# Four graph layers in one kernel: normalisation and one layer's weights on ScalarE, a reciprocal on columns, two rows loaded in place, and new orders of work

## The chip, the cores and the metric

The kernel runs on one core of a Trainium2 chip. The metric is device time in microseconds for one launch over the whole batch of 32 graphs. An execution under the profiler gives the trace that is read here; its own time stands in the table below.

## What is computed

There are 32 graphs of 512 nodes with 256 values a node, one adjacency matrix for all of them, and four attention layers. After each, the layer's input is added and the rows are normalised. Layer 0 of the reference holds two attentions, so the kernel has five: its "layers" 0 and 1 are the reference's layer 0 (one head each, 512 and 256 wide), its layers 2, 3 and 4 the reference's layers 1, 2 and 3 (8, 4 and 4 heads). The reference, cut:

```python
def _layernorm(x, axis=-1, eps=1e-5):
    m = jnp.mean(x, axis=axis, keepdims=True)
    v = jnp.var(x, axis=axis, keepdims=True)
    return (x - m) / jnp.sqrt(v + eps)
...
        def _gat(inp, adj_mask, W, a):
            h = jnp.matmul(inp, W)
            F_ = h.shape[-1]
            f1 = jnp.matmul(h, a[:F_, 0])
            f2 = jnp.matmul(h, a[F_:, 0])
            e = jax.nn.leaky_relu(f1[:, :, None] + f2[:, None, :], ALPHA)
            if adj_mask is not None:
                e = jnp.where(adj_mask[None, :, :] > 0, e, NEG_INF)
            att = jax.nn.softmax(e, axis=2)
            h_prime = jnp.einsum('bij,bjf->bif', att, h)
            return jax.nn.elu(h_prime)
...
    x = _layernorm(x + _L0_gnn_ref(x, adj, ...), axis=-1)
    x = _layernorm(x + _L1_gnn_ref(x, adj, adj[None], ...), axis=-1)
    x = _layernorm(x + _L2_gnn_ref(x, adj, ...), axis=-1)
    x = _layernorm(x + _L3_gnn_ref(x, adj, ...), axis=-1)
```

`_L0_gnn_ref` is mlp1, an attention without a mask, mlp2, an attention with the mask; each attention's result goes through a second elu and gets its input added. `_L1_gnn_ref` weighs the attention with a power of the adjacency and ends in a product with `W_out`. The other two are plain masked attentions with four heads.

## The kernel before

A graph's 512 nodes are four tiles of 128. Each engine has its own written list of steps (`SCHEDULE`), one iteration of an endless pipeline; the tildes ahead of a step say how many iterations behind the newest graph it works, so that up to four graphs are in work at once. `whole_iteration` lays the list out four times ahead of the loop, once as the loop's body (28 times), and three times behind it, leaving out steps whose graph doesn't exist. Engines meet in semaphores only. Nothing is reordered: the lists are the order.

There are three sets of buffers: A for layer 0, B for layers 1 and 2, C for layers 3 and 4. TensorE's results go through eight banks in turn. A layer runs thus. `h` is the product with the weights, with the score columns f1 and f2 at its end; ScalarE copies it out (`h` L958). `rows` turns the score columns into rows (TensorE), ScalarE copies them (L1008), SyncE writes them to DRAM (`fw`) and reads each row back onto all partitions (`f1`). VectorE takes the maximum of the rows (L680) and makes a diagonal of it (L683), TensorE spreads it (`score` L1166), VectorE makes the arguments (`score`), ScalarE the exponentials (`exps`). With several heads the weights take two values only, chosen by a step matrix: `products` (L830) and `rest1`, `rest2` (L837, L596) split the values into three bf16 parts, ScalarE makes the step matrix `tm` (`step`, L1056), VectorE masks it (`T`, L844) and for layers 3 and 4 takes its complement `nm` (`N`, L850), TensorE multiplies (`heads`, `heads_n`, L1203), VectorE combines and divides (`combine`, `quotient`), ScalarE makes the elu, VectorE adds it (`residual3`), and `stats`, `rstd`, `norm` normalise:

```python
                    for t in range(NT):
                        dve.tensor_scalar(out[:, t, :], ly.stage.t[:, t, :], ly.mv[:, t, 0:1], ly.rstd[:, t:t + 1],
                                          ALU.subtract, ALU.mult).then_inc(ly.norm_steps.sem, 1)
```

Layers 0 and 1 have one head. Their full weight matrix is made by VectorE (`wide_weights`, L732), for layer 1 multiplied by the mask (`mask`), and TensorE multiplies it (`wide_out`). For layer 0 the sum over the weights (`den`) comes out of a product with ones as the same 512 numbers on all partitions, and VectorE takes a reciprocal of 128x512 (L741).

The two places that the prediction speaks of most are the start of layer 3's heads (TensorE: `xT.3`, `h.3`, `rows.3`, `score.3`, `heads.3`) and the start of layer 4 (`xT.4`, which needs layer 3's `norm`).

## Time and profile before

| | us |
|---|---|
| time, median of 3 runs | 4489.43 (4486.64 to 4494.09) |
| the profiled execution's own time | 4487.84 |
| its span | 4486.3 |
| TensorE busy (matmul) | 4020.5, 90% |
| VectorE busy | 3716.9, 83% |
| ScalarE busy | 2598.4, 58% |
| GpSimd busy | 1009.6, 23% |

Busy shares are means over the span. Since the engines run fixed lists, what an operation costs is read where an engine waits for it, and the list of waits together with the timeline of one loop body tells that.

### The profile page before, as it was taken

The numbers are of one execution on the slowest core, as the hardware profiler recorded it, in microseconds if no ns is written. First come the engines' busy times: TensorE is split into PE (matmuls) and PEld (weight loads), VectorE is DVE, ScalarE is ACT, GpSimd is POOL, SyncE is SP. The second block draws the span as 40 slices with busy tenths as digits, with TensorE's granted clock in tenths as the row PEclk, the third lists the DMA queues.
The fourth block names the chain that finished last, engine by engine and source line by source line (L and its number), as shares of the span: only waits on it lengthen the run. The fifth ranks groups of instructions, "written<-read, shape, count | busy, mean of one in ns | idle before, by whom it ended". The sixth has DMA issues, their size and how long they took to land.

```text
span 4486.3 us, 125998 instructions
## 1 busy us (share of the span) xinstructions
PE 4020.5 (90%) x48676; PEld 3119.6 (70%) x48676; DVE 3716.9 (83%) x7308; ACT 2598.4 (58%) x4935; POOL 1009.6 (23%) x716
## 2 busy tenths in 40 slices
PE   6899998899899999999999999999999999999974
PEld 4677766777767677767677667777667777676763
DVE  5688888888888888888888888888888888888886
ACT  2556555656555656555666555665556565556552
POOL 0122212222222222212222212222122222222221
PEclk8999999999999999999999999999999999999987
DMA  2111111111111111111111111111112111111110
GB/s 73 44 42 49 56 42 46 58 41 49 53 44 47 54 41 54 51 42 51 51 39 58 46 42 57 46 45 56 41 46 58 41 50 53 44 46 53 40 48 29
DMA packets 108206, 215.97 MB, mean 48 GB/s; under 512 B 17824, under 2 KB 19616, under 8 KB 107744
## 3 DMA queue, kind: packets, MB, share of 16 engines
q1 hardware_dynamic: 93120, 158.25, 11.5%
q0 software_dynamic: 13824, 50.34, 3.4%
q8 instruction: 439, 7.19, 0.6%
q14 instruction: 23, 0.19, 0.0%
q10 hardware_dynamic: 800, 0.00, 0.0%
HBM read 190.58 MB, written 17.96 MB: 46 GB/s over the span
## 4 chain that ended last, share of the span: by engine, by line
PE 61%; DVE 16%; issue 10%; ACT 7%; DMA 5%; DVEq 0%; ACTq 0%; POOL 0%; SPq 0%; POOLq 0%
PE bank L1122 32%; PE bank L1203 19%; ACT tm L1056 4%; DMA f_rows<-f_dram 3%; PE bank L1231 3%; DVE tm L844 3%; PE bank L1248 3%; PE bank L1114 3%; DVE nm L850 3%; DVE regionB L830 2%; DVE regionC L837 2%; DMA f_dram<-rows 1%; ACT rows L1008 1%; DVE mx L680 1%; ACT xTB L958 1%
## 5 line engine op out<-in xcount | busy, mean ns | idle before, releaser
L1056 ACT ACTIVATE tm<-f_rows,steep 128x512 bf16<-128x512 f32 x2048 | 1291.0, 712 | 86.1 <-PE bank L1203 42.3
L1203 PE MATMUL bank<-regionC,tm 128*128 128x65 bf16 x12288 | 494.8, 203 | 187.3 <-DVE regionC L837 161.1
L1203 PEld LDWEIGHTS bank<-regionC,tm 128*128 128x128 bf16 x12288 | 463.9, 104 | 202.3 <-issue 197.0
L596 POOL TENSOR_TENSOR regionC<-regionC 128x520 bf16<-128x520 f32 x256 | 392.0, 1550 | 937.5 <-DVE regionC L837 937.5
L590 POOL TENSOR_TENSOR rstd<-ve,minus_half 128x4 f32<-128x4 f32 x128 | 142.7, 1114 | 1998.9 <-DVE ve L809 1998.9
L1203 PE MATMUL bank<-regionC,nm 128*128 128x65 bf16 x12288 | 467.2, 197 | 48.5 <-DVE nm L850 48.5
L1203 PEld LDWEIGHTS bank<-regionC,nm 128*128 128x128 bf16 x12288 | 431.5, 100 | 60.5 <-issue 32.9
L1122 PE MATMUL bank<-wx,regionA 128*128 128x256 f32 (+1 forms) x2048 | 462.5, 381 | 1.9 <-DVE wx L632 1.9
L1122 PE MATMUL bank<-regionA 128*128 128x512 f32 x1024 | 461.7, 599 | 0.0
L1203 PEld LDWEIGHTS bank<-regionB,tm 128*128 128x128 bf16 x12288 | 400.8, 97 | 50.8 <-issue 41.8
L844 DVE TENSOR_TENSOR tm<-tm,maskT 128x2048 bf16<-128x2048 bf16 x256 | 363.9, 1421 | 74.3 <-ACT tm L1056 73.7
L1122 PEld LDWEIGHTS bank<-wx,regionA 128*128 128x128 f32 x2048 | 382.5, 189 | 57.5 <-DVE wx L632 2.8
L1203 PE MATMUL bank<-regionB,tm 128*128 128x66 bf16 x12288 | 411.1, 193 | 6.0 <-DVE tm L844 3.5
L844 DVE TENSOR_TENSOR tm<-tm,priorT 128x2048 bf16<-128x2048 bf16 x256 | 339.1, 1325 | 3.7 <-ACT tm L1056 3.7
L1122 PEld LDWEIGHTS bank<-regionA 128*128 128x128 f32 x1024 | 190.5, 191 | 217.0 <-issue 217.0
L1042 ACT ACTIVATE vhC<-hpC 128x512 f32<-128x512 f32 x128 | 79.9, 624 | 446.9 <-DVE hpC L896 446.9
L850 DVE TENSOR_TENSOR nm<-maskT,tm 128x2048 bf16<-128x2048 bf16 x256 | 314.3, 1228 | 1.0
L596 POOL TENSOR_TENSOR regionB<-regionB 128x528 bf16<-128x528 f32 x128 | 236.8, 1869 | 206.0 <-DVE regionB L837 206.0
L1122 PE MATMUL bank<-wx,xTC 128*128 128x264 f32 x1024 | 249.6, 397 | 15.9 <-ACT xTC L958 15.9
L1122 PE MATMUL bank<-hB,regionB 128*128 128x259 f32 x1024 | 238.7, 385 | 4.3 <-DVE regionB L737 4.3
L680 DVE TENSOR_REDUCE mx<-rows 2x1 f32<-2x512 f32 (+2 forms) x160 | 107.8, 674 | 160.1 <-ACT rows L1008 159.1
L1122 PEld LDWEIGHTS bank<-wx,xTC 128*128 128x128 f32 x1024 | 185.9, 191 | 68.7 <-ACT xTC L958 38.8
(155 smaller groups left out, 7065.2 us busy)
## 6 DMA issues: line engine op xcount, KB each, us to landing
f_rows<-f_dram SPq DMA_DIRECT2D x576, 256.0 KB, 3.3
x_in<-in_x_dram POOLq DMA_DIRECT2D x32, 512.0 KB, 4.3
xB<-in_x_dram POOLq DMA_DIRECT2D x32, 512.0 KB, 4.4
out_dram<-tC POOLq DMA_DIRECT2D x32, 512.0 KB, 3.4
w<-in_L_gnn_mlp_w_dram SPq DMA_DIRECT2D x2, 512.0 KB, 6.8
regionC<-in_adj_dram SPq DMA_DIRECT2D x1, 1024.0 KB, 8.6
wx<-in_L_gnn_W_fc_dram SPq DMA_DIRECT2D x1, 1024.0 KB, 10.8
f_dram<-rows SPq DMA_DIRECT2D x64, 2.0 KB
```

What stands on the lines that cost most here:

```text
L590: gp.tensor_tensor(ly.rstd[:, :], ly.ve[:, :], minus_half[:, :], ALU.pow).then_inc(ly.rstd_ready.sem, 1)
L596: gp.tensor_tensor(flat(x2, t), flat(x1, t), upper(x1, t), ALU.subtract).then_inc(L[l].rest2_ready.sem, 1)
L680: ins = dve.tensor_reduce(ly.mx[0:2 * H, :], fr[l], AX.X, ALU.max)
L830: dve.tensor_tensor(x0[:, two, :, a, 0:F], h, x0[:, two, :, a, F:F + 1].broadcast_to([P, 2, H, F]), ALU.mult).then_inc(ly.product_ready.se ...
L844: dve.tensor_tensor(x, x, mask, ALU.min).then_inc(L[l].T_ready.sem, 1)
L850: dve.tensor_tensor(nm[nm_slot[job]][:, :, :].rearrange("p t n -> p (t n)"), maskT[:, :, :].rearrange("p t n -> p (t n)"), tm[tm_slot["T", ...
L1056: act.activation(tm[tm_slot[job]][:, t, :], f1_rows[f1_slot["f1", l, h]][:, :], ACT.Relu, scale=STEEP, bias=L[l].steep[:, t, h:h + 1]).the ...
L1114: last = pe.transpose(out[:, n * P:(n + 1) * P], src[:, t, k * P:(k + 1) * P], ident[:, :])
L1122: last = pe.matmul(out[:, 0:n], lhsT(k), rhs(k), start=(k == 0), stop=(k == K - 1))
L1203: last = pe.matmul(out[:, t * n:(t + 1) * n], w[:, j, t * P:(t + 1) * P], x, start=(t == 0 and j == 0 and part == 0), stop=(t == NT - 1 an ...
L1231: last = pe.matmul(out[:, 0:n].rearrange("p (h f) -> p h f", h=8), priorT[:, j, t * P:(t + 1) * P], x[:, :, 1, :], start=(part == 0 and j ...
L1248: last = pe.matmul(out[:, n * D:(n + 1) * D], Bs.xT[:, k, t * P:(t + 1) * P], woT[:, k, :], start=(k == 0), stop=(k == KD - 1))
```

## The change

1. `norm` of layers 1 to 4 moves from VectorE to ScalarE, as an Identity activation with scale rstd and bias shift = -mean * rstd. VectorE makes -mean (one operation of 128x4 in `stats`), GpSimd multiplies it by rstd (a second operation in `rstd`).
2. Layer 1's weights are made by ScalarE: relu(v * r - u), and `mask` adds u back and multiplies by the mask, in one operation of VectorE in place of the one it had.
3. `den` multiplies the other way round: four products with one column of ones put the sums on columns, VectorE's reciprocal is 128x4, four transposes (`rden`) spread it back to rows, ScalarE copies it.
4. f1 of layers 0 and 1 is loaded straight into the buffer in which it is worked on, no longer into one of the ring of rows, which grows from 3 to 4.
5. Semaphores are merged, and all five lists are written anew.

```diff
@@
-TM_RING, NM_RING, F1_RING = 4, 2, 3
+TM_RING, NM_RING, F1_RING = 4, 2, 4
...
-        wide_out.0.2 wide_out.0.3 ~oT skip.3 ~wout.0 ~wout.1 mlp2.0 mlp2.1 ~xT.3 ~h.3.0 ~h.3.1 ~h.3.2 ~h.3.3
-        ~rows.3 h.1.0 h.1.1""",
...
+        ~wout.1 mlp2.0 mlp2.1 ~xT.3 h.1.0 h.1.1 h.1.2 h.1.3 ~h.3.0 rows.1 ~h.3.1 ~h.3.2 ~h.3.3 score.1 ~rows.3
+        res.0 ~score.3""",
...
                 def f1(r, l, h):
 
                     job = ("f1", l, h)
-                    free_ring(sp, f1_freed, job, f1_users[job], r)
+                    if l == 0:
+                        if follows(r):
+                            sp.wait_ge(L[0].y_steps.sem, L[0].y_steps.upto(r, 0))
+                    elif l == 1:
+                        if follows(r):
+                            sp.wait_ge(product_done["oT",].sem, product_done["oT",].upto(r, 0))
+                    else:
+                        free_ring(sp, f1_freed, job, f1_users[job], r)
+                    out = L[l].stage.zb if l in WIDE else f1_rows[f1_slot[job]]
...
                 def rstd(r, l):
                     ly = L[l]
-                    gp.wait_ge(ly.norm_steps.sem, ly.norm_steps.upto(r, 10))
+                    gp.wait_ge(ly.norm_steps.sem, ly.norm_steps.upto(r, 11))
                     gp.tensor_tensor(ly.rstd[:, :], ly.ve[:, :], minus_half[:, :], ALU.pow).then_inc(
                         ly.rstd_ready.sem, 1)
+                    gp.wait_ge(ly.rstd_ready.sem, ly.rstd_ready.upto(r, 1))
+                    gp.tensor_tensor(ly.shift[:, :], ly.shift[:, :], ly.rstd[:, :], ALU.mult).then_inc(
+                        ly.rstd_ready.sem, 1)
...
                 def mask(r, t):
                     dve.wait_ge(L[1].pT_steps.sem, L[1].pT_steps.upto(r, t + 1))
-                    dve.tensor_tensor(Bs.pT[:, t, :], Bs.pT[:, t, :], maskT[:, t, :], ALU.mult).then_inc(masked.sem, 1)
+                    dve.scalar_tensor_tensor(out=Bs.pT[:, t, :], in0=Bs.pT[:, t, :], scalar=L[1].u[:, t, 0:1],
+                                             in1=maskT[:, t, :], op0=ALU.add, op1=ALU.mult).then_inc(masked.sem, 1)
 
                 def den(r):
                     dve.wait_ge(*is_ready(("den",), r))
-                    dve.reciprocal(A.rden[:, :], bank(("den",))[:, :]).then_inc(rden_ready.sem, 1)
+                    if follows(r):
+                        dve.wait_ge(product_done["rden",].sem, product_done["rden",].upto(r, 0))
+                    dve.reciprocal(A.rec[:, :], bank(("den",))[:, 0:NT]).then_inc(rec_ready.sem, 1)
...
+                        dve.tensor_scalar(ly.shift[:, :], ly.mv[:, :, 0], -1.0, None, ALU.mult).then_inc(done.sem, 1)
...
+                def norm(r, l):
+                    ly = L[l]
+                    out = {1: Bs.x, 2: C.x, 3: C.x, 4: C.t}[l]
+                    if l == 2:
+                        if follows(r):
+                            act.wait_ge(L[4].t_ready.sem, L[4].t_ready.upto(r, 0))
+                    act.wait_ge(ly.rstd_ready.sem, ly.rstd_ready.upto(r, 2))
+                    for t in range(NT):
+                        act.activation(out[:, t, :], ly.stage.t[:, t, :], ACT.Identity, scale=ly.rstd[:, t:t + 1],
+                                       bias=ly.shift[:, t:t + 1]).then_inc(ly.normed.sem, 1)
...
+                def wide_weights1(r, t):
+
+                    ly = L[1]
...
+                        act.wait_ge(ly.exp_ready.sem, ly.exp_ready.upto(r, 4))
+                    act.activation(Bs.pT[:, t, :], Bs.rb, ACT.Relu, scale=ly.v[:, t, 0:1],
+                                   bias=ly.nu[:, t, 0:1]).then_inc(ly.pT_steps.sem, 1)
...
                 def den(r):
-                    products(("den",), 1, lambda k: ones[:, :], lambda k: A.pT_sum, NODES,
-                             lambda k: pe.wait_ge(pT_summed.sem, pT_summed.upto(r, NT - 1)))
+
+                    out = begin(("den",))
+                    pe.wait_ge(pT_summed.sem, pT_summed.upto(r, NT - 1))
+                    for t in range(NT):
+                        last = pe.matmul(out[:, t:t + 1], A.pT_sum[:, t * P:(t + 1) * P], ones[:, 0:1],
+                                         start=True, stop=True)
+                    end(("den",), last)
+
+                def rden(r):
+
+                    out = begin(("rden",))
+                    pe.wait_ge(rec_ready.sem, rec_ready.upto(r, 1))
+                    for t in range(NT):
+                        last = pe.transpose(out[:, t * P:(t + 1) * P], A.rec[:, t:t + 1].broadcast_to([P, P]),
+                                            ident[:, :])
+                    end(("rden",), last)
```

How the lists move instructions is seen at three places. The first is TensorE from `xT.3` (the transposes of xC, stage C's input) to the first of `heads.3` (regionC, tm). Before, with a jump to the loop's start behind the first group of `h.1` (wx, xTA):

```order
L1114 MATMUL bank<-ident,xC 128x128 x8
L1122 MATMUL bank<-wx,xTC 128x264 x8
L1159 MATMUL bank<-ident,hC 8x128 x4
L1122 MATMUL bank<-wx,xTA 128x258 x4
L1166 MATMUL bank<-dg,ones 128x4
L1122 MATMUL bank<-wx,xTA 128x258 x4
L1159 MATMUL bank<-ident,hB 2x128 x4
L1203 MATMUL bank<-regionC,tm 128x65 x64
```

The same stretch in the changed kernel, with the jump behind `score.3` (the second dg, ones):

```order
L1143 MATMUL bank<-ident,xC 128x128 x8
L1151 MATMUL bank<-wx,xTA 128x258 x8
L1151 MATMUL bank<-wx,xTC 128x264 x2
L1188 MATMUL bank<-ident,hB 2x128 x4
L1151 MATMUL bank<-wx,xTC 128x264 x6
L1195 MATMUL bank<-dg,ones 128x1
L1188 MATMUL bank<-ident,hC 8x128 x4
L1143 MATMUL bank<-ident,xTA 128x128 x4
L1195 MATMUL bank<-dg,ones 128x4
L1151 MATMUL bank<-hB,regionB 128x259 x16
L1246 MATMUL bank<-regionC,tm 128x65 x32
```

All of `h.1` and `wide_out.1` (hB, regionB) now stand ahead of `heads.3`, and layer 3's products with the weights behind layer 1's. The second place is TensorE from the last of `heads.3` to `xT.4` (xC again). Before:

```order
L1203 MATMUL bank<-regionC,nm 128x65 x48
L1114 MATMUL bank<-ident,x_in 128x128 x8
L1114 MATMUL bank<-ident,xTA 128x128 x4
L1122 MATMUL bank<-hB,regionB 128x259 x4
L1114 MATMUL bank<-ident,xTA 128x128 x4
L1122 MATMUL bank<-hB,regionB 128x259 x12
L1122 MATMUL bank<-xTA,w 128x512 x8
L1114 MATMUL bank<-ident,xC 128x128 x8
```

In the changed kernel:

```order
L1246 MATMUL bank<-regionC,nm 128x65 x48
L1246 MATMUL bank<-regionC,tm 128x65 x16
L1143 MATMUL bank<-ident,x_in 128x128 x8
L1151 MATMUL bank<-xTA,w 128x512 x8
L1143 MATMUL bank<-ident,xC 128x128 x8
```

Between the heads and `xT.4` stand `xT.0` (x_in) and `mlp1` (xTA, w) alone now. The third place is ScalarE around `rows.0` (rows, 2x512), behind the copies of `h.0.3` (regionA). Before:

```order
L958 ACTIVATE regionA<-bank 128x256
L958 ACTIVATE regionA<-bank 128x258
L1008 ACTIVATE rows<-bank 2x512
L1056 ACTIVATE tm<-f_rows,steep 128x512 x16
L1024 ACTIVATE u<-u_0 128x4
```

In the changed kernel:

```order
L957 ACTIVATE regionA<-bank 128x256
L957 ACTIVATE regionA<-bank 128x258
L1084 ACTIVATE tm<-f_rows,steep 128x512 x8
L1021 ACTIVATE rows<-bank 2x512
L1084 ACTIVATE tm<-f_rows,steep 128x512 x8
```

Two of layer 2's step matrices (eight relus) have moved ahead of the copy of layer 0's rows.

## Rows read from the trace of the kernel before

**Rows 1.** Line L571 (GpSimd, load of x): duration ns, first and last start

```profile
L571 POOLq FUSED_REGOPS  x28: 42/43/48, 464.7 to 4127.3; - x28
```

**Rows 2.** Windows, one loop body: us, busy (x) PE PEld DVE ACT POOL, PEclk, DMA share, GB/s

```profile
1905.50:2040.60 135.10, 125.07 (x1522) 97.18 (x1522) 114.25 (x228) 80.87 (x154) 31.57 (x22) 0.96 0.15 48
```

**Rows 3.** Waits of TensorE in the same loop body: us, times, longest

```profile
PE bank L1203 <- DVE regionC L837: 4.4, 1, 4.4
PE bank L1166 <- issue: 1.7, 1, 1.7
PE bank L1203 <- DVE tm L844: 0.8, 1, 0.8
PE bank L1203 <- DVE nm L850: 0.7, 1, 0.7
PE bank L1248 <- ACT xTB L958: 0.7, 1, 0.7
```

**Rows 4.** Windows of 3 us around the junction, columns as in rows 2

```profile
1960.00:1963.00 3.00, 1.26 (x7) 0.81 (x6) 0.68 (x5) 0.58 (x3) 0.00 (x0) 1.00 0.22 71
1963.00:1966.00 3.00, 2.83 (x8) 1.71 (x6) 2.88 (x6) 0.94 (x5) 0.00 (x0) 0.54 0.58 195
```

**Rows 5.** Timeline of TensorE: start, us, instructions [idle before, releaser]

```profile
1958.64 1.91 PE L1122 MATMUL bank<-wx,xTA 128*128 128x258 f32 x8
1962.60 3.23 PE L1122 MATMUL bank<-wx,xTA 128*128 128x258 f32 x8
1971.46 3.68 PE L1203 MATMUL bank<-regionC,tm 128*128 128x65 bf16 x64 [4.41 <-DVE regionC L837]
1984.66 1.69 PE L1203 MATMUL bank<-regionC,nm 128*128 128x65 bf16 x48
1994.96 7.03 PE L1122 MATMUL bank<-xTA,w 128*128 128x512 f32 x16
2001.83 1.04 PE L1114 MATMUL bank<-ident,xC 128*128 128x128 f32 x8
```

**Rows 6.** Groups by line: count, busy us, mean ns of one, idle before

```profile
L1122 PE MATMUL bank<-hpA,ones 128*128 128x512 f32 x64 | 36.1, 647 | 6.4 <-POOL hpA L606 6.4
L837 DVE TENSOR_TENSOR regionC<-regionC 128x1040 f32<-128x1040 f32 x128 | 164.5, 1285 | 0.0
L830 DVE TENSOR_TENSOR regionC<-hC,regionC 128x512 f32<-128x512 f32 x256 | 159.8, 688 | 7.7 <-ACT regionC L1025 0.6
L680 DVE TENSOR_REDUCE mx<-rows 2x1 f32<-2x512 f32 (+2 forms) x160 | 107.8, 674 | 160.1 <-ACT rows L1008 159.1
L1008 ACT ACTIVATE rows<-bank 2x512 f32<-2x512 f32 (+2 forms) x160 | 93.9, 587 | 66.1 <-PE bank L1159 63.8
L741 DVE RECIPROCAL zbA<-bank 128x512 f32<-128x512 f32 x32 | 107.3, 3352 | 1.0 <-PE bank L1122 1.0
L958 ACT ACTIVATE hC<-bank 128x264 f32<-128x264 f32 x256 | 100.5, 392 | 103.2 <-PE bank L1122 103.2
L1047 ACT ACTIVATE vhB<-vhB,neg_one 128x512 f32<-128x512 f32 x64 | 46.3, 724 | 2.1
L1044 ACT ACTIVATE vhB<-vhB 128x512 f32<-128x512 f32 x64 | 40.4, 632 | 2.0
L1122 PEld LDWEIGHTS bank<-hpA,ones 128*128 128x128 f32 x64 | 9.8, 193 | 6.8 <-DVE wx L632 6.8
L563 POOL MEMSET minus_half<- 128x4 f32 x1 | 0.1, 102 | 0.0
```

**Rows 7.** Timeline of GpSimd: the powers of layer 2 and layer 3

```profile
1949.27 1.02 POOL L590 TENSOR_TENSOR rstd<-ve,minus_half 128x4 f32<-128x4 f32 x1 [31.61 <-DVE ve L809]
...
1998.28 1.42 POOL L590 TENSOR_TENSOR rstd<-ve,minus_half 128x4 f32<-128x4 f32 x1 [22.19 <-DVE ve L809]
```

**Rows 8.** The chain in order of time: layer 4's rows to DRAM and back

```profile
2009.18 1.37 DMA f_dram<-rows
2010.57 3.10 DMA f_rows<-f_dram
```

More of the change, by code:

```diff
@@ L38 @@
     "tensor": """
-        ~~score.3 ~h.1.2 ~h.1.3 ~rows.1 ~~heads.3.0.0 ~~heads.3.1.0 ~score.1 ~~heads_n.3.0.0 ~~heads.3.2.0
-        ~~heads_n.3.0.1 ~~heads_n.3.1.0 ~~heads_n.3.1.1 ~~heads.3.0.1 ~~heads.3.1.1 ~~heads_n.3.2.0
-        ~~heads.3.3.0 ~~heads_n.3.2.1 ~~heads.3.2.1 ~~heads.3.3.1 ~~heads_n.3.3.0 ~~heads_n.3.3.1 ~~skip.0
-        xT.0 ~res.0 ~wide_out.1.0 ~res.1 ~wide_out.1.1 ~wide_out.1.2 ~wide_out.1.3 mlp1.0 mlp1.1 mlp1.2 mlp1.3
-        ~~xT.4 ~~h.4.0 ~~h.4.1 ~~h.4.2 ~~h.4.3 ~xT.2 ~skip.2 ~~rows.4 ~h.2.0 ~h.2.1 ~h.2.2 ~~score.4 ~h.2.3
@@ L76 @@
[L76 to L82 removed]
+        ~wide_out.1.0 ~wide_out.1.1 ~wide_out.1.2 ~wide_out.1.3 ~~heads.3.0.0 ~~heads_n.3.0.0 ~~heads_n.3.0.1
@@ new lines @@
+        ~~heads.3.1.0 ~~heads.3.0.1 ~res.1 ~~heads_n.3.1.0 ~~heads.3.2.0 ~~heads_n.3.1.1 ~~heads_n.3.2.0
+        ~~heads_n.3.2.1 ~~heads.3.1.1 ~~heads.3.2.1 ~~heads.3.3.0 ~~heads_n.3.3.0 ~~heads_n.3.3.1
+        ~~heads.3.3.1 xT.0 mlp1.0 mlp1.1 mlp1.2 mlp1.3 ~~xT.4 ~~h.4.0 ~~h.4.1 ~~h.4.2 ~~h.4.3 ~xT.2 ~~rows.4
+        ~h.2.0 ~h.2.1 ~~score.4 ~h.2.2 ~h.2.3 h.0.0 ~rows.2 h.0.1 h.0.2 ~score.2 h.0.3 ~~heads_n.4.0.0
+        ~~heads.4.0.0 ~~heads.4.0.1 ~~heads_n.4.0.1 rows.0 ~~heads_n.4.1.0 ~~heads_n.4.1.1 score.0
@@ L168, in build_program @@
                 per_kind[kind] = number[job] + 1
-    f1_jobs = [("f1", *at) for _, engine, step, at in steps if engine == "sync" and step == "f1"]
-    behind_of.update({("f1", *at): behind for behind, engine, step, at in steps if step == "f1"})
+    f1_jobs = [("f1", *at) for _, engine, step, at in steps if engine == "sync" and step == "f1" and at[0] in MULTI]
+    behind_of.update({("f1", *at): behind for behind, engine, step, at in steps if step == "f1" and at[0] in MULTI})
     def ring(users, n):
@@ L982, in mlp1 @@
                     relu(("mlp1", c), r, A.oT[:, c, :], mlp1_ready, b1[:, c:c + 1])
+                def rden(r):
+                    copy(("rden",), r, A.rden[:, :], rden_ready)
                 def mlp2(r, c):
@@ L1253, in skip @@
                     pass
-                return {"skip": skip, "xT": xT, "mlp1": mlp1, "h": h, "rows": rows, "score": score, "den": den,
+                return {"skip": skip, "xT": xT, "mlp1": mlp1, "h": h, "rows": rows, "score": score, "den": den, "rden": rden,
                         "wide_out": wide_out, "mlp2": mlp2, "res": res, "heads": heads, "heads_n": heads_n, "all_v": all_v,
```

182 lines of the change are left out of this document (88 added, 94 removed).

## The prediction

> **What bounds the kernel now.** Start with the span in the table: 4486.3 us, with 1.5 us around it, since the profiled execution took 4487.84; the median of the three runs is 4489.43, 0.04% away, so the sum below is made against 4487.8. Next comes the period. GpSimd's register step ahead of the load of x runs 28 times inside the loop, from 464.7 to 4127.3 [rows 1]: 27 periods of 135.65 us. One execution is thus 28 equal loop bodies with three iterations before and two and a half behind that work at nearly the same pace. I count a change of one period 31 times.
>
> Third comes what one period is made of. From 1905.5 to 2040.6 TensorE is busy 125.07 of 135.1 us, VectorE 114.25 and ScalarE 80.87 [rows 2]. TensorE sets the pace and is idle 10.0 us. Who ends these waits [rows 3]: the split copy of layer 3's values on VectorE (L837) 4.4, "issue" 1.7, the masked step matrices (L844) and their complements (L850) 0.8 and 0.7, the copy of layer 2's transposed output (xTB) 0.7; small pieces make the rest. So more than half sits at one place, the **junction**: after xT.3, until heads.3 can begin. There is a second loss there. The granted clock is 0.54 (1.2 of 2.4 GHz in most of it) in 1963:1966, after a window in which TensorE was busy 1.26 of 3 us [rows 4]. Eight passes 258 columns wide take 3.23 us there against 1.91 just before, and 64 head products take 3.68, 0.057 each, where 48 later ones take 1.69, 0.035 each [rows 5]. I put the half-speed loss at 1.3 + 1.6 + 0.75 for the score and nm products behind = 3.65 us. The junction costs 7.4 idle + 3.65 slow = 11.0 us in each period. The 1.7 us of "issue" stand at score.3, the first TensorE instruction of a loop body: the jump back.
>
> **The change, part by part.**
>
> *Work taken from VectorE.* The reciprocal of 3.35 us [rows 6] shrinks to one on 128x4, sixteen norms go to ScalarE, and so do layer 1's four weights; each norm gets one small operation for shift instead. TensorE waits little for VectorE outside the junction: 0.8 + 0.7 [rows 3]. That relief is worth at most those 1.5 us.
>
> *TensorE's own work.* den was two passes of 0.65 [rows 6], overlapped by a third. It becomes eight one-column passes, each with a full weight load, 0.193 at most [rows 6], 0.13 if it runs like the eight transposes of xT.4 (1.04 in all [rows 5]): 1.0 to 1.5. rden adds four transposes, 0.5. Sum +0.7 (0.5 to 1.1).
>
> *ScalarE's prices.* Four norms of 128x256 with scale and bias per partition: no such row. A 264-column copy takes 0.392; a bias pointer costs 0.724 - 0.632 = 0.09 [rows 6]. Two pointers: 0.57, of which about 0.1 overlaps, so 4 take 2.0; bounds 1.4 (no pointer cost) and 2.4. *GpSimd's second multiply* on 128x4: bounds 0.10 (memset of 128x4) and 1.42 (the power) [rows 6, 7]; I take 0.3, since the power is the costly function.
> The Trainium skill (ScalarE: Activation LUTs, What ACT_TABLE_LOAD costs) gives 186 ns plus 0.833 per column and 93 for each pointer; by it a norm would take 0.585, four 2.06, which moves the sum by 0.06; for the bias pointer the trace agrees (0.724 - 0.632), and no row of before shows a scale pointer.
>
> *The junction in the new order.* TensorE now runs h.1, one tile of h.3, rows.1, three tiles of h.3, score.1, rows.3, res.0, score.3 and then wide_out.1. Count from the end of rows.1. h.3 ends at 2.9; its last copy lets rows.3 start at 3.4 (0.2 idle), done 3.95; res.0 until 4.4; the copy of the rows (0.59), the maximum (0.67) [rows 6] and the diagonal (0.2) let score.3 start at 5.7 (1.3 idle). VectorE then does score, two products of 0.69 and the first split copy (1.29) [rows 6]: 3.5 us behind score.3's start, 9.2, in the same steps as before; then mask.0 (0.69). wide_out.1 starts at 10.0: 4.0 idle. Each later mask comes 0.6 apart, 0.5 more. f1's round trip, 1.37 + 3.10 from the copy of the rows [rows 8], ends at 5.2 and is covered. The jump back (1.7) falls inside the 4.0 and is free. Idle 6.0, and the slow clock stays: nearest row 3.65, but the work is 2 us earlier resumed and partly paced by masks, I take 2.0. The junction: 8.0 against 11.0, **-3.0**. wide_out.1 (7 us) then covers the rest of layer 3's preparation.
>
> *Layer 3 into layer 4.* In exchange, behind heads.3 only xT.0 and mlp1 are left to cover the road to xT.4: 0.9 + 6.9 = 7.8, where before there were 15.5 (from 1986.3 to 2001.83 [rows 5]) with no wait. The road, from the end of the last head: combine 0.5; quotient 0.9; the two elus, behind the copies of xT.0 on ScalarE, until 4.2; residual, statistics, residual, statistics 2.7: 6.9; aggregate, ve and shift 0.7: 7.6; power 1.02 to 1.42 [rows 7], 8.9; multiply 0.3, 9.2; norm.3 2.0: 11.2. Against 7.8 (+0.3 for mlp1's wait on the copy) TensorE waits 3.1. Bounds 2.2 (norms 1.4, multiply 0.1) and 4.8. The clock may then drop again: nothing, or 1.3 as behind the junction's first gap; I take 0.6. Term **+4.0**.
>
> *rows.0 behind two step matrices.* ScalarE did rows.0 ahead of sixteen relus; now eight relus of 0.63 start distance stand in front of it. They end 5.0 us behind h.0.3's copy; the copy of the rows, maximum and diagonal take 1.6 more, so score.0 can start 7.1 us after h.0.3's products, and the head products in front of it on TensorE last 4.9. Wait 2.2; 0.5 more where heads.2.0.1 wants GpSimd's third part (two 2 us operations behind the second split copy). The 1.5 of L844 and L850 before disappear in these: **+1.2**.
>
> *The end of layer 2.* wide_out.0.3 is put behind oT, which hides the copy xTB: **-0.7**. norm.2 is longer by 1.0 (2.0 + 0.3 + 0.1 less 1.4): mlp2 covers all but 0.2: **+0.2**.
>
> Sum per period: -3.0 + 4.0 + 1.2 - 0.7 + 0.2 + 0.7 = **+2.4 us**. 31 times 2.4 = 74: 4487.8 + 74 = **4562 us**, 1.7% slower.
>
> **The rivals.**
>
> *Faster: VectorE runs ahead.* If the road from heads.3 to xT.4 and the one to score.0 fit under their cover, because VectorE with less work is never late, 4.0 + 2.7 us go away: 2.4 - 6.7 = -4.3 per period, 4355. Half of that is 4450. For it: before, all of layer 4's stretch runs nearly without idle time. Against it: the road is serial and over three engines; each step is priced alone, no queueing in it. It decides when the road is under 8.8 us, which is 2.4 less than I add up. 0.25.
>
> *Same: the terms cancel.* With norms at 1.4 (-0.6), full clock behind xT.4's wait (-0.6) and 1.2 of the junction's 2.0 us of slow clock gone, 2.4 is used up: 4488. For it: each is within its bounds. Against: all three have to fall together. 0.08.
>
> *Slower still: the clock.* Three waits over 2 us in a period instead of one or two. If the clock halves behind each of xT.4's and score.0's waits as at the junction (3.65 there), 2 to 4 us are added: 2.4 + 2.5 = 4.9, 4640. For it: 1.7 us of idle time plus small gaps were followed by 0.54 [rows 4]. Against: both waits stand between dense stretches. 0.18.
> The Trainium skill (TensorE: Matmul & The Clock Gate, HAM oscillation) says that idle gaps send the array back to half speed and that it must earn full speed again each time, which speaks against this change.
>
> **How the numbers follow.** Forecast 0.49 (its own range 4505 to 4610), slower still 0.18, same 0.08, faster 0.25. A measurement of this kernel tells a change from none at about 0.2%, 9 us. The forecast and the clock rival together make slower 0.67. The range leaves out one in ten on each side: above 4640, and below 4430, where the faster rival would have to be more than half true.
>
> **What would show it.** In the changed kernel's profile: a period near 138; TensorE's wait ahead of the products of hB and regionB (wide_out.1) near 4 us and none at the jump; a wait of about 3 us ahead of the transposes of xC in layer 4, ended by ScalarE's norm; about 2 us at score.0, ended by VectorE's diagonal; norms of 0.5 to 0.6 us; GpSimd's multiply below 0.5; no wait at the product with woT. I am wrong if xT.4's wait is under 1 us, or if wide_out.1 starts within 2 us of score.3.

## The result and the profile after

The changed kernel takes **4633.42 us** (median of 4 runs, 4632.11 to 4636.44) against 4491.76 (4 runs, 4486.64 to 4496.3): ratio 1.0312, 95% interval 1.0297 to 1.0326. It is slower, on the forecast side and inside the wide range of 4430 to 4640, but by 142 us where I had 74. That is above the forecast's own range (4505 to 4610) and next to the 4640 of the rival "slower still".

The page of the kernel after, span and busy times (columns as in the table ahead of the prediction):

```profile
span 4630.5 us, 127492 instructions
PE 4119.7 (89%) x48996; PEld 3169.7 (68%) x48996; DVE 3342.3 (72%) x6796; ACT 2953.2 (64%) x5639; POOL 1001.8 (22%) x844
```

VectorE lost 375 us of work and ScalarE gained 355, as the change says. The span rose all the same, and TensorE is busy 99 us longer. The change's own products explain 18 of them: den 34.3 and rden 19.9 us, where den took 36.1 [rows 6]. For the rest it works more of the time at the low clock, 0.935 granted in the mean over the span against 0.952 before.

First the period, which answers to [rows 1, 2]. A period runs from one of GpSimd's loads of x to the next. These are two of them in the kernel after, with the columns of [rows 2]:

```profile
2146.40:2288.20 141.80, 130.60 (x1531) 100.08 (x1530) 102.56 (x212) 91.91 (x177) 31.25 (x27) 0.93 0.14 46
2288.20:2426.10 137.90, 126.49 (x1531) 97.36 (x1530) 103.16 (x212) 91.92 (x177) 31.26 (x27) 0.95 0.15 47
```

There are two kinds of period, 15 short ones of 137.6 to 137.9 and 11 long ones of 141.3 to 142.2 us (one more takes 140.1), with a mean of 139.43 over the 27 from 473.64 to 4238.38. They come in a fixed order: long, short, short, long, short. The difference between the two shown, 3.9 us, is busy time of TensorE (130.60 against 126.49, with the same 1531 instructions) at a lower granted clock (0.93 against 0.95). Before, the mean was 135.65. In the spans, 4630.5 - 4486.3 = 144.2: the 28 loop bodies, from the first store to the loop's last (3797.7 before, 3903.15 after), carry 105.5, which is 3.77 each; the fill ahead of them carries 18.0 and the drain 20.7.

TensorE's waits in the short period, 2288.2 to 2426.1 (us, times, longest); they answer to [rows 3]:

```profile
PE bank L1151 <- DVE regionB L743: 4.4, 3, 3.9
PE bank L1195 <- DVE dg L698: 3.1, 2, 1.8
PE bank L1151 <- DVE hpB L793: 2.2, 1, 2.2
PE bank L1246 <- DVE nm L849: 0.6, 1, 0.6
PE bank L1202 <- DVE vhB L881: 0.6, 1, 0.6
```

And the places in TensorE's timeline (start, us, instructions, idle before and who ended it), which answer to [rows 5]. Behind them stand the long period's and the short period's wide_out.0.0, and mlp1 with xT.4 of a later short period.

```profile
2316.57 0.35 PE L1195 MATMUL bank<-dg,ones 8*128 8x4 f32 x2 [1.29 <-DVE dg L698]
2320.82 1.23 PE L1151 MATMUL bank<-hB,regionB 128*128 128x259 f32 x2 [3.90 <-DVE regionB L743]
2323.74 8.02 PE L1151 MATMUL bank<-hB,regionB 128*128 128x259 f32 x28 [0.23 <-DVE regionB L743]
...
2347.42 8.82 PE L1151 MATMUL bank<-xTA,w 128*128 128x512 f32 x16 [2.17 <-DVE hpB L793]
2356.19 1.09 PE L1143 MATMUL bank<-ident,xC 128*128 128x128 f32 x8
...
2388.61 0.38 PE L1195 MATMUL bank<-dg,ones 2*128 2x1 f32 x2 [1.81 <-DVE dg L698]
```

```profile
2271.38 5.38 PE L1151 MATMUL bank<-regionA 128*128 128x512 f32 x8
...
2410.97 3.68 PE L1151 MATMUL bank<-regionA 128*128 128x512 f32 x8
...
2485.03 7.13 PE L1151 MATMUL bank<-xTA,w 128*128 128x512 f32 x16 [2.16 <-DVE hpB L793]
2493.78 1.09 PE L1143 MATMUL bank<-ident,xC 128*128 128x128 f32 x8 [1.63 <-ACT xC L1011]
```

The reader sees: score.3 1.29 us late and wide_out.1 3.90 late (1.3 and 4.0 in the forecast); wide_out.1 from 2320.82 to the next product at 2331.59, 10.8 us for what takes 7.2 at the full clock; a wait at mlp1 (hpB, L793) and none at the transposes of xC; score.0 1.81 late. In five of the periods mlp1 runs at the full clock (7.13 us against 8.82), and then the transposes of xC do wait, 1.63 us for ScalarE's norm. The prices that the trace of before could not show, from the groups of the kernel after (count, busy us, mean ns, idle before):

```profile
L1011 ACT ACTIVATE xC<-tC,shift,rstd 128x256 f32<-128x256 f32 x128 | 66.5, 591 | 33.1 <-POOL shift L605 33.1
L1055 ACT ACTIVATE regionB<-hpB,nu,v 128x512 f32<-128x512 f32 x128 | 93.7, 802 | 1.3
L605 POOL TENSOR_TENSOR shift<-shift,rstd 128x4 f32<-128x4 f32 x128 | 25.9, 202 | 10.0
L602 POOL TENSOR_TENSOR rstd<-ve,minus_half 128x4 f32<-128x4 f32 x128 | 156.9, 1226 | 1754.8 <-DVE shift L819 1754.8
L1202 PE MATMUL bank<-ones,hpA 128*128 128x1 f32 x256 | 34.3, 255 | 30.4 <-DVE vhB L881 23.8 <-POOL hpA L621 6.6
L1211 PE MATMUL bank<-ident,recA 128*128 128x128 f32 x128 | 19.9, 278 | 0.0
```

### The profile page after: what moved, and what is told of

It is laid out like the page before. It is cut to its first block and busy times, and to the rows that moved or that the text cites. A ratio compares the mean times of both kernels' runs of the same rounds, so it can differ in the third digit from the quotient of the medians.

```text
span 4630.5 us, 127492 instructions
## 1 busy us (share of the span) xinstructions
PE 4119.7 (89%) x48996; PEld 3169.7 (68%) x48996; DVE 3342.3 (72%) x6796; ACT 2953.2 (64%) x5639; POOL 1001.8 (22%) x844
## 3 DMA queue, kind: packets, MB, share of 16 engines
q8 instruction: 413, 6.77, 0.6%
## 5 line engine op out<-in xcount | busy, mean ns | idle before, releaser
L1151 PE MATMUL bank<-regionA 128*128 128x512 f32 x1024 | 480.6, 619 | 0.0
L1246 PE MATMUL bank<-regionC,nm 128*128 128x65 bf16 x12288 | 443.5, 195 | 27.2 <-DVE nm L849 27.2
L1151 PE MATMUL bank<-hB,regionB 128*128 128x259 f32 x1024 | 340.8, 494 | 140.4 <-DVE regionB L743 140.4
L1246 PE MATMUL bank<-regionC,tm 128*128 128x65 bf16 x12288 | 452.9, 196 | 8.8 <-DVE tm L843 8.8
L1246 PE MATMUL bank<-regionB,tm 128*128 128x66 bf16 x12288 | 433.3, 195 | 9.7 <-DVE tm L843 4.2
L1246 PEld LDWEIGHTS bank<-regionC,tm 128*128 128x128 bf16 x12288 | 426.6, 99 | 14.5 <-DVE tm L843 8.9
L1151 PEld LDWEIGHTS bank<-hB,regionB 128*128 128x128 f32 x1024 | 239.5, 245 | 231.6 <-DVE regionB L743 175.8
L1151 PE MATMUL bank<-xTA,w 128*128 128x512 f32 x512 | 274.7, 698 | 70.1 <-DVE hpB L793 68.8
L843 DVE TENSOR_TENSOR tm<-tm,priorT 128x2048 bf16<-128x2048 bf16 x256 | 311.6, 1226 | 4.9 <-ACT tm L1084 4.9
L611 POOL TENSOR_TENSOR regionB<-regionB 128x528 bf16<-128x528 f32 x128 | 201.1, 1599 | 290.4 <-DVE regionB L836 290.4
```

Source lines behind the costliest of these rows:

```text
L611: gp.tensor_tensor(flat(x2, t), flat(x1, t), upper(x1, t), ALU.subtract).then_inc(L[l].rest2_ready.sem, 1)
L843: dve.tensor_tensor(x, x, mask, ALU.min).then_inc(L[l].T_ready.sem, 1)
L1151: last = pe.matmul(out[:, 0:n], lhsT(k), rhs(k), start=(k == 0), stop=(k == K - 1))
L1246: last = pe.matmul(out[:, t * n:(t + 1) * n], w[:, j, t * P:(t + 1) * P], x, start=(t == 0 and j == 0 and part == 0), stop=(t == NT - 1 an ...
```

## The experiments

Each ratio is against the kernel before, run on the same chip in the same session. Between sessions the median of the kernel before moved from 4482.68 to 4491.76 us, so a difference between changed kernels of different sessions is good to some 9 us. "Old lists" are the engines' lists of the kernel before, "new lists" those of the change. A "bank turn" is a step's use of the next of TensorE's eight result banks.

### Operations or lists

**All operations of the change in the old lists.** The edit is the list table. The new steps had to be given places, so "old lists" holds for all other steps, with two exceptions: rden takes the bank turn of skip.1 on TensorE, and divide.0 stands five combines later on VectorE. In short:

```
-        ~wide_weights.1.0 ... ~~norm.3 ... ~norm.1 ... ~norm.2 ... ~~norm.4 ~score.3.0     (vector)
+        ~h.1.1 ~~~norm.4 ~~exps.3 ... ~exps.1 ~wide_weights1.0 ... ~~norm.3 ~~xT.4          (scalar)
+        ~norm.1 ~~h.4.2 ... ~step.2.7 rden ... mlp2.0 ~norm.2 ~xT.3                         (scalar)
```

> All operations of the change (norms and layer 1's weights on ScalarE, reciprocal on columns, rows loaded in place, ring of 4), but in the lists of before; the new steps stand where the old ones stood or at the next place where ScalarE was idle, and rden takes the place of an unused bank turn. Theory 'order': the loss of 142 us sits in the new lists; this one stays within 1% of the kernel before, 4450 to 4530 us, with the junction at about 11 us lost per period as before and no wait over 1 us at score.0. Rival 'operations': the longer road through GpSimd and ScalarE and the eight weight loads of den cost it wherever they stand; then it is over 4590 us.

Measured: 4579.3, ratio 1.0208 (1.0191 to 1.0225): the operations, in these places, cost 93 us and the new lists 54 more. It lies between the ranges of both theories, so neither had all of it. Three of TensorE's waits over its whole span (in all, times, longest):

```profile
PE bank L1247 <- DVE regionC L837: 195.4, 32, 9.1
PE bank L1144 <- ACT xC L1012: 61.0, 63, 11.6
PE bank L1144 <- ACT xB L1012: 26.7, 32, 4.2
```

The waits for xC and xB, which ScalarE has normalised, have grown: 1.0 us at xT.4, 0.2 at xT.3 and 0.7 at xT.2 in a period. Before, TensorE waited for these two buffers four times in the whole span, 24.7 us in all.

**All but the normalisations, in the old lists** (norm.1 to norm.4 back on VectorE, no shift, no second step on GpSimd):

```
-                    for t in range(NT):
-                        act.activation(out[:, t, :], ly.stage.t[:, t, :], ACT.Identity, scale=ly.rstd[:, t:t + 1],
-                                       bias=ly.shift[:, t:t + 1]).then_inc(ly.normed.sem, 1)
+                    for t in range(NT):
+                        dve.tensor_scalar(out[:, t, :], ly.stage.t[:, t, :], ly.mv[:, t, 0:1], ly.rstd[:, t:t + 1],
+                                          ALU.subtract, ALU.mult).then_inc(ly.normed.sem, 1)
```

> All operations of the change but one in the lists of before: the normalisations stay on VectorE (layer 1's weights on ScalarE, layer 0's reciprocal on columns, rows of layers 0 and 1 in place). The version with the normalisations on ScalarE as well took 4579, 93 us more than before. Theory N (the normalisations carry the loss: GpSimd's second step of 0.4 us, the shift and four products of ScalarE of 2.06 us against VectorE's, on the roads to xT.3, xT.4 and rows.3, some 3 us in a period): 4490 to 4510 here, within 0.5% of before. Theory O (den's and rden's passes, 0.7 us of TensorE in a period, and the weights on ScalarE ahead of elu.1 carry it): 4550 to 4575 here, nearly all of the 93 stays.

Measured: **4420.76**, ratio 0.9854 (0.9838 to 0.9871). The direction is theory N's, the size is beyond it: the normalisations, in the places that they have above, cost 158 us, and what is left of the change makes the kernel 65 us faster than before. Its periods are 133.1 us in the mean, those of the version above 138.0.

**Only the reciprocal on columns and the rows in place:**

> Of the change only layer 0's reciprocal on columns (8 small passes for den, 4 transposes for rden, a copy on ScalarE) and the rows of layers 0 and 1 landing in place, in the lists of before; normalisations and layer 1's weights stay on VectorE. By the prediction's sum the TensorE work is 0.7 us in a period, 22 us in all, if nothing hides it: 4505 to 4515. If the 2.6 us that VectorE wins by the shorter reciprocal shorten its road to the next wait, 4480 or less. The difference to the kernel with the weights on ScalarE as well prices the weights: VectorE loses 4 operations and ScalarE gains 4 of 0.8 us; theory: no more than 10 us either way; rival: their 3.2 us stand ahead of elu.3 and cost 1 us in a period, 30 us.

Measured: 4432.84, ratio 0.988 (0.9863 to 0.9896). So most of the gain, 53 of 65, comes with this small part, and moving layer 1's weights to ScalarE is worth 12 more. The expectation put a gain down to VectorE's shorter reciprocal. But TensorE's waits for VectorE did not shrink: the one at heads.3 grew, from 161.1 to 188.4 us over the span. What went is the 1.7 us of "issue"; the section on fillers comes back to it.

**The new lists with the normalisations on VectorE:**

> The changed kernel with its new lists, but the normalisations back on VectorE, each right behind its statistics (norm.4 at the end of the list). In the lists of before, taking the normalisations off ScalarE was worth 158 us (4579 to 4421). Theory N (the normalisations alone carry the loss, the lists add a fixed 54): about 4475 here, within 0.5% of before. Rival L (the new lists were laid out for the normalisations on ScalarE, their VectorE order leaves no room for the wait on GpSimd's power behind stats.2 and stats.1): VectorE stands 1.3 us and more at norm.2, norm.1 and norm.4 ahead of what is due, and the time stays at 4600 or more.

Measured: 4668.44, ratio 1.0406 (1.0389 to 1.0424), in the range of rival L. TensorE's waits in one period, 2014.3 to 2154.3:

```profile
PE bank L1147 <- DVE regionB L740: 4.4, 3, 3.9
PE bank L1191 <- DVE dg L695: 3.1, 2, 1.8
PE bank L1147 <- DVE hpB L790: 2.2, 1, 2.2
PE bank L1139 <- DVE hpB L902: 1.4, 1, 1.4
```

The first three are the waits of the changed kernel to a tenth of a microsecond, whoever normalises. They belong to the lists. The fourth is new: VectorE does norm.4 (1.46 us) right ahead of layer 2's last combine and quotients and is 1.4 us late with them. Only this wait is of the kind that rival L named. Four medians in a square:

| us | norms on VectorE | norms on ScalarE |
|---|---|---|
| old lists | 4421 | 4579 |
| new lists | 4668 | 4633 |

The two halves of the change are not additive. In the old lists ScalarE's normalisations cost 158; in the new ones they gain 35. The new lists cost 248 by themselves and 54 where ScalarE normalises. Each of the four differences is above the 9 us by which sessions differ. None is a price of the operation alone: the next pair of runs shows how much of the 158 is the place.

### Which normalisation, and its place

**norm.4 alone on ScalarE,** between h.1.1 and exps.3, and **the same norm.4 behind wide_weights1.3:**

```
-        ~h.1.0 ~h.1.1 ~~~norm.4 ~~exps.3 ... ~wide_weights1.2 ~wide_weights1.3
+        ~h.1.0 ~h.1.1 ~~exps.3 ... ~wide_weights1.2 ~wide_weights1.3 ~~~norm.4
```

> The fast version of the old lists (reciprocal on columns, weights on ScalarE, rows in place; 4421) with one normalisation, norm.4, on ScalarE between h.1.1 and exps.3; the other three on VectorE. All four on ScalarE cost 158 us, 4.7 in a period, by the timeline: 1.0 at xT.4 (norm.3), 0.7 at xT.2 (norm.1), 0.2 at xT.3 (norm.2), 0.5 at rows.1 (norm.4 ahead of exps.3 and rows.1), and 1.5 of half clock behind these waits. Theory: norm.4 alone costs its share at rows.1 and the clock behind it, 0.5 to 1.3 in a period, and frees VectorE at the head of layer 3, so 4430 to 4460. Rival: norm.4 is the one that brings the half clock back at rows.1, and 4500 or more comes out; or VectorE's 1.3 us saved at the junction shorten heads.3's wait of 5.8 and 4390 comes out.

> As the kernel with norm.4 alone on ScalarE (4476, 55 us above the same kernel with norm.4 on VectorE), but norm.4 stands behind wide_weights1.3 on ScalarE, where that engine is idle for 5.85 us ahead of elu.3.0, and no longer between h.1.1 and exps.3. Theory P (the place, not the operation, costs: 2.06 us of ScalarE ahead of exps.3, the row's landing and step.3.0 delay VectorE's masks and heads.3 by 1.0 us in a period, with the slow clock behind it): the 55 us go, and as VectorE was idle for 2.5 us behind norm.4 its shorter list wins nothing: 4415 to 4430. Rival: the longer road over GpSimd's second step and the shift (0.4 + 0.16 us), or the half clock from another cause, carries part of the 55, and 4440 or more stays.

Measured: 4476.11, ratio 0.9974 (0.9965 to 0.9984), above my range for it; then 4421.05, ratio 0.9855 (0.9838 to 0.9871). The same four instructions cost 55 us in one place and nothing in another. ScalarE's timeline of the first, two of TensorE's waits over its span, and the same two of the second:

```profile
1956.10 2.06 ACT L1025 ACTIVATE tC<-tC,shift,rstd 128x256 f32<-128x256 f32 x4
...
1958.38 0.63 ACT L971 ACTIVATE hB<-bank 128x258 f32<-128x258 f32 x2
```

```profile
PE bank L1260 <- DVE regionC L850: 196.0, 32, 9.1
PE bank L1202 <- ACT hB L971: 32.3, 33, 1.0
```

```profile
PE bank L1260 <- DVE regionC L850: 187.9, 32, 8.9
PE bank L1202 <- ACT hB L971: 16.2, 33, 0.6
```

norm.4 stands for 2.06 us ahead of layer 3's exponentials and of ScalarE's last two copies of layer 1's h (hB). So rows.1 on TensorE, which needs these copies, waits 1.0 us in every period where it waits 0.5 without it: 16 us over the span. heads.3 waits 6.78 in place of 5.78 in nine of the periods, but 5.7 to 5.9 or 4.8 in the others: 8 us over the span. And TensorE is busy 27 us longer than in the version with norm.4 on VectorE (4007.0 against 3979.8) with the same 48996 instructions, at a granted clock of 0.953 against 0.962. Together these are 51 of the 55 us. On VectorE norm.4 had been free: that engine then waits 2.5 us for hC anyway. If the shares add, norm.4's is 55 of the 158, and norm.1 to norm.3 carry 103 together, which I did not split. In the timeline their waits are the 1.0, 0.7 and 0.2 us above; whether other places would free them as well was not tried.

### Three edits of the changed kernel

**rows.0 earlier on ScalarE:** `~step.2.0 rows.0 ~step.2.1` in place of `~step.2.0 ~step.2.1 rows.0`.

> The changed kernel with one word of ScalarE's list moved: rows.0 stands between layer 2's first two step matrices, no longer behind both. The wait of TensorE at score.0 is 1.8 us in every period, and in some 40% of the periods the clock is at half behind it, which makes them 4 us longer. Theory 'the wait drops the clock': the wait falls under 0.5 us, the long periods vanish, and 27 to 31 periods win 1.8 + 0.4 x 4 = 3.4 us each: about 4530 us. Rival 'the long periods come from elsewhere (den's wait)': 1.8 us a period alone, about 4578 us, with periods of 4 us more still there.

Measured: 4646.79, ratio 1.0359 (1.0342 to 1.0376), 13 us slower than the change. Waits over the span:

```profile
PE bank L1246 <- DVE nm L849: 100.8, 34, 12.5
PE bank L1195 <- DVE dg L698: 70.4, 67, 8.5
```

score.0's wait went (dg 120.0 before this edit, 70.4 now) and came back one step on: nm 27.2 before, 100.8 now. The expected gain of 100 us did not come. The long periods stayed (141.4 to 142.3), so score.0's own wait is not needed for them. nm now comes 2.81 us late in every period; in the long ones the 48 products behind it take 2.82 us, in the others 1.67 to 1.73. The wait is the same in both kinds, so its length does not tell them apart, in this kernel as in the changed one, where score.0 is 1.8 us late in every period.

**Bank 7 freed earlier:** residual1.1.1 ahead of quotient.3.0 and quotient.3.1 on VectorE.

> The changed kernel with one step of VectorE's list moved: residual1.1.1, which empties the bank of res.1 that mlp1.0 needs, stands ahead of the two quotients of layer 3 and no longer behind them. In the changed kernel TensorE waits 2.2 us at mlp1.0 for it and none at xT.4. Theory 'the road to xT.4 binds, the bank only hides it': the wait at mlp1.0 falls under 0.6 us and one of 1.5 to 3 us appears at xT.4, ended by ScalarE's norm; the time stays within 20 us of 4633. Rival 'the bank alone was the loss': no wait at xT.4, 2 us a period and the slow clock behind it won, 4560 us or less.

Measured: 4698.24, ratio 1.0473 (1.0455 to 1.049), 65 us slower than the change, where the theory had it within 20.

```profile
PE bank L1143 <- ACT xC L1011: 146.2, 33, 12.9
...
PE bank L1151 <- DVE hpB L793: 14.0, 29, 4.1
```

The wait at mlp1 fell from 68.8 to 14.0 us, and the one at xT.4, 37.6 in the changed kernel, rose to 146.2. The road from heads.3 to xT.4 binds, as forecast; the wait for the bank only stands in front of it, and what was moved ahead of the quotients made the road longer. The five periods with 1.63 us at xT.4 in the changed kernel say the same: where mlp1 is faster, TensorE waits for the norm.

**A filler at the junction:** 16 products of the identity into wide_out.1.0's bank ahead of the real ones.

> The changed kernel with 16 products of the identity with itself (32 passes of 128 columns, about 3.6 us) put into the bank of wide_out.1's first tile before its real products, in the 3.9 us in which TensorE waits for layer 1's masks. Nothing else is changed, and the real products overwrite them. Theory 'clock': wide_out.1, 10.2 to 11.2 us from first to last product now, takes 7.5 to 8, so a period is 3 us shorter and the run about 4540 us. Rival 'the products are slow for another reason (masks, banks)': no change, or 0.3 us a period longer because the filler runs over: 4633 to 4645 us.

Measured: 4651.22, ratio 1.0364 (1.0347 to 1.0382). TensorE's timeline:

```profile
2186.51 1.15 PE L1223 MATMUL bank<-ident 128*128 128x128 f32 x8 [0.44 <-issue]
2190.15 5.07 PE L1223 MATMUL bank<-ident 128*128 128x128 f32 x24 [2.49 <-issue]
2195.05 7.16 PE L1151 MATMUL bank<-hB,regionB 128*128 128x259 f32 x32
2202.05 1.20 PE L1250 MATMUL bank<-regionC,tm 128*128 128x65 bf16 x32
```

wide_out.1 does run at the full clock now, 7.16 for 32 passes, so it was the clock that made it slow. But the filler itself runs at the low one (5.07 / 24 = 0.21 a pass, granted clock 0.50) behind a stall of 2.49 us that nothing in the profile ends, and in this body it ends late by more than it saves: from score.3 (2185.72) to heads.3 (2202.05) it is 16.3 us, where it is 15.0 in the body shown above (2316.57 to 2331.59). The kernel is 18 us slower than the change. The filler is the first thing behind this kernel's jump; the next section comes to that stall.

### Fillers ahead of heads.3, in the old lists

The edit, ahead of the wait for T.3.0, with 14 or 22 products:

```
+                        if (l, h) == (3, 0):
+                            out = begin(("T", 3, 0))
+                            for _ in range(14):
+                                pe.matmul(out[:, 0:P], ident[:, :], ident[:, :], start=True, stop=True)
```

> The kernel before with 14 products of the identity (28 passes) into the bank of T.3.0 while TensorE waits there for layer 3's rows (4.4 us in a period), so that it isn't idle before heads.3. Theory C (the idle time brings the half clock, and work in it keeps the full clock): the heads of layer 3 run at the full clock, and some 2.3 to 3 us in a period go: about 4415, faster than either kernel. Rival: the filler itself runs at the half clock (107 ns a pass, 3.0 us) and the clock rises no earlier than it did with the real products, as at the junction of the changed kernel, or the filler ends later than the rows come: 4480 to 4510, no change.

> The fast version of the old lists (4421, TensorE waits 5.8 us for layer 3's rows and then works 3.65 us at the half clock) with 14 products of the identity, 28 passes, in the bank of T.3.0 ahead of heads.3. In the kernel before these 28 passes took 62 us off the time: the stall of 1.7 us and the half clock at rows.1 went, but heads.3 still began at the half clock (3.63 for 64 passes). In this version that first stretch is gone already. Theory S (the filler's gain and the change's gain are the same 3 us in a period): 4415 to 4425, no gain over 4421. Rival C (the idle time before heads.3 brings the half clock there, and less of it keeps the clock): heads.3's 64 passes fall from 3.65 to 2.3 and 4370 to 4390 comes out.

> As the kernel with 14 products, but 22 (44 passes, about 5.2 us at 0.117 a pass, of a wait of 5.8), so that TensorE is idle for only some 0.6 us ahead of heads.3. Rival C's strongest case: heads.3 begins at the full clock, 64 passes in 2.3 us instead of 3.65, nm 1.2, and the time falls by 1.3 to 2 us in a period, to 4360 to 4385. Theory S (the clock falls there whatever fills the wait, as it fell after 28 passes in the kernel before): 4415 to 4425; if the filler itself runs at the half clock, it ends 2 to 4 us after the rows and 4480 or more comes out.

Below, "the fast version" is the one of 4420.76, with all but the normalisations in the old lists. Measured: before with 14: 4423.48, ratio 0.9862 (0.9845 to 0.9878). The fast version with 14: 4474.61, 0.9977 (0.9967 to 0.9987), **slower** by 54 us; with 22: 4422.82, 0.9859 (0.9842 to 0.9875), no change. Neither theory foresaw a filler that costs 54 us when it is small and nothing when it is larger. The timelines tell. First TensorE in the kernel before with 14 products, then in the fast version with 14, then with 22:

```profile
1940.84 3.29 PE L1215 MATMUL bank<-ident 128*128 128x128 f32 x28
1946.78 3.63 PE L1203 MATMUL bank<-regionC,tm 128*128 128x65 bf16 x64 [2.65 <-DVE regionC L837]
```

```profile
1954.95 0.38 PE L1192 MATMUL bank<-dg,ones 8*128 8x4 f32 x2 [1.71 <-issue]
1955.26 3.43 PE L1148 MATMUL bank<-wx,xTA 128*128 128x258 f32 x8
```

```profile
1935.37 0.38 PE L1192 MATMUL bank<-dg,ones 8*128 8x4 f32 x2
1938.61 5.08 PE L1255 MATMUL bank<-ident 128*128 128x128 f32 x44
1944.54 2.31 PE L1243 MATMUL bank<-regionC,tm 128*128 128x65 bf16 x64 [0.86 <-DVE regionC L844]
```

With 14 products in the kernel before, heads.3 still begins at the low clock (3.63 for 64 passes): the gain is not where theory C put it. It lies ahead of the filler, at score.3, the first TensorE instruction of a loop body. There the kernel before has a stall that it shares with the second of these and with no other kernel in the old lists. The kernel before (timeline, TensorE's waits over the whole span, and the row of the instruction queue: packets, MB, share), and then the fast version without filler:

```profile
1962.29 0.37 PE L1166 MATMUL bank<-dg,ones 8*128 8x4 f32 x2 [1.74 <-issue]
PE bank L1166 <- issue: 51.1, 27, 2.3
q8 instruction: 439, 7.19, 0.6%
```

```profile
1938.52 0.38 PE L1192 MATMUL bank<-dg,ones 8*128 8x4 f32 x2
1938.83 2.01 PE L1148 MATMUL bank<-wx,xTA 128*128 128x258 f32 x8
q8 instruction: 413, 6.77, 0.6%
```

The stall comes 27 times, once for each jump back of 28 bodies, 51 us in all. In 19 of them the eight passes behind it run low, 2.63 to 3.69 us (3.23 in [rows 5]) against 2.01, and rows.1 a little: some 26 us more. Of these 77 us a longer wait for layer 3's rows without the stall (188.4 us in the kernel with the reciprocal on columns, against 161.1 over the span) takes 27 back. The 50 us left are the gain of 53 of that kernel, and most of the 65 and 62 of the other two. All kernels in the old lists jump back at this place, but only two stall. Both of them, and the kernel with the filler at the junction (441), have 26 to 28 packets more on the instruction queue, of (7.19 - 6.77) / 26 MB = 16 KB each. The version with 22 products has 442 packets and no such stall, so the packets alone do not decide. Why one length of code stalls and another not stays open; no kernel here was made to tell.

The Trainium skill (Runtime: NRT & Kernel Launch, Instruction fetch mechanics) says that an engine's code is refilled in blocks of 16 KiB by a DMA queue of its own and that the crossing is mostly hidden. The size of the packets agrees with it. The same section of the Trainium skill says that a taken branch out of the part already loaded has to wait for a fetch of its target. The place of the 1.74 us, the jump, agrees with that; but most kernels here take the same jump without a stall, and no run shows what the stalled engine waited for.

The kernel with 22 products shows one thing more. Its granted clock is 0.985 over the span, against 0.962 of the fast version, and heads.3 takes 2.31 us for 64 passes against 3.65. Yet the time is the same, since TensorE, once faster, waits for VectorE again behind heads.3: for dg and tm (L696, L851) 87.0 us over the span against 49.9 in the fast version. The low clock at heads.3 cost nothing.

## Why the prediction was right, and where it missed

**The direction held, the mechanism in part.** The change is slower for the kind of reason forecast: waits at the junction and at score.0, and the road from heads.3 to xT.4. The forecast was +2.4 us a period and a period "near 138". The short periods, 137.6 to 137.9, are that. The mean is 139.43, and 144.2 us is the whole, twice the 74 forecast. One of the forecast's own signs of being wrong was met: "if xT.4's wait is under 1 us". It is nothing in most periods.

**What bounds the kernel: one reading failed.** "The 1.7 us of issue ... the jump back" is at the jump, but is no price of a jump: the kernels with the same lists and other code lengths jump without it. I counted its disappearance as a gain of the new order ("falls inside the 4.0 and is free"). The gain comes with the change's operations in the old lists as well, and with a bare filler. So the kernel before carried 50 to 65 us that a small edit removes. Against the 4421 of the fast version the change costs 213 us.

**The junction (-3.0): idle time right, clock too small.** Idle 6.2 (1.29 + 0.27 + 0.27 + 3.90 + 0.46) against 6.0. For "I take 2.0" of low clock: wide_out.1 lost 3.3 us in the short periods (10.77 - 0.46 of waits - 7.0) and 4.2 in the long ones. The term was -1.5 to -0.6 in place of -3.0. The bound at hand, 3.65 from the row nearest to it, would have been the better choice.

**Layer 3 into layer 4 (+4.0): size right, place wrong.** The wait is 2.17, and 8.82 - 7.03 = 1.8 of low clock: 4.0. But it stands at mlp1.0, which wants bank 7; that bank is emptied by a residual of layer 1 (L793), which stands behind layer 3's quotients on VectorE. I had followed no bank. The road itself took 11.7 us, from the end of the heads at 2344.36 to norm.3's end at 2356.06, where I had 11.2. It is the road that sets the size: in the five periods with mlp1 at the full clock the 1.7 us come back as 1.63 at xT.4, and the edit that freed the bank moved the wait there too.

**rows.0 and score.0 (+1.2):** 1.81 against 2.2, and 0.61 at nm against 0.5; less the 1.5 of before, +0.9.

**Left out: den.** Its products wait 0.6 to 1.0 us for combine (vhB, L881), 23.8 us in all.

**The end of layer 2 (-0.7, +0.2):** no wait at woT's product, none at xT.3: -0.7 and 0.

**TensorE's own work (+0.7), and the prices:** (34.3 + 19.9 - 36.1) / 32 = +0.6, at the lower end of the range; norm 0.591 (four 2.08; I had 2.0), second step 0.202 (0.3), power 1.226 in the mean, within 1.02 and 1.42.

With these sizes the short period's sum is -1.5 + 4.0 + 0.9 + 0.6 - 0.7 + 0.6 = +3.9, where 137.9 - 135.65 = +2.25 is measured. Of the 1.65 between them 0.55 is the choice of the body: the terms are read against one of 135.1 us, and the mean before is 135.65. The other 1.1 overlap with something that I can't name. That the forecast of +2.4 hit the short period is therefore in part luck: its sum was 1.5 too low, most of it at the junction, and about as much of the measured terms overlaps.

**Left out: the long periods.** "Slower still: the clock" had 0.18, with low clock behind the waits at xT.4 and score.0. The second part came true in some four periods of ten. From score.0 to den it is 22.8 us there and 21.5 in a short period (+1.3), wide_out.0.0 takes 5.38 instead of 3.68 (+1.7), and wide_out.1 at the junction 11.9 instead of 10.9 with its waits (+0.9): 3.9 us. In the mean that is 139.43 - 137.9 = 1.5, all that stands between the short period's 2.25 and the bodies' 3.77. What turns it on is open: the waits at wide_out.1, mlp1 and score.0 (3.90, 2.16 and 1.81 us) have the same lengths in both kinds of period. With the ends below they bring the time next to this rival's 4640, though by 1.5 us a period where it had 2.5.

The Trainium skill (TensorE: Matmul & The Clock Gate, HAM oscillation) says that idle gaps send the array back to half speed. The trace agrees behind the 3.90 us wait (granted clock 0.50 from 2320.8 to 2325.8), and behind the one of 2.17 in most periods (0.53 from 2347.4 to 2350.4); in five it does not (1.00 from 2485.0 to 2488.0, behind 2.16 us). That the regained speed is worth time is another matter: the version with 22 products shows it is not, where VectorE comes next.

**Left out: the ends.** "I count a change of one period 31 times" held for the pace, not for fill and drain: their 38.7 us are what 10 periods of 3.77 cost, where I counted 3. A likely reason, which no run isolates, is that fill and drain have less other work to cover a wait.

**The cause.** The square of four medians says what the sum could not: the new lists' own waits (mask and wide_out.1, bank 7, score.0) and the low clock behind them are the price, 248 us. What each of them is worth is not shown: the three edits that aimed at one each only moved it or lost more. ScalarE's normalisations, which cost 158 in the old lists, gain 35 in the new, where VectorE is late. The change pays for room that the old lists didn't need.

## What to carry to other kernels

Separate operations from their order before either is judged: here one part gained 65 us, one cost 158 and one 248, each by itself, and all of them together cost 142. An operation moved to a less busy engine costs by what stands behind it there: norm.4 on ScalarE cost 55 us ahead of layer 3's exponentials and nothing 20 us later. An "issue" wait at a jump and a low clock are readings of one build; look whether they stay when the code length changes before they enter a sum, and ask of a low clock what waits behind it, as three kernels with granted clocks of 0.961, 0.962 and 0.985 took the same 4421 to 4423 us.
